# The flag of uncounted edges is made in the last block but one; block 1 is prepared four tiles sooner

## The chip, the cores and the metric

The kernel runs on one core of a Trainium2 chip. The metric is the device time of one execution in microseconds. A profile of one execution shows five engines: PE (matrix products), DVE (vector), ACT (scalar), POOL (GpSimd, which here issues indirect gathers) and SP (which here issues plain DMAs).

## The reference

A graph layer with 6250 nodes of 256 features, 206250 edges sorted by destination, and 16 relations:

```python
transformed = jnp.einsum('ni,rio->rno', h, weight)          # weight: 16 x 256 x 256
msg = transformed[rel_type, src] * norm
out = jax.ops.segment_sum(msg, dst, num_segments=h.shape[0])
x = _layernorm(x + out, axis=-1)
```

All in float32. `src` and `rel_type` are drawn at random; `dst` is sorted and each node has 33 edges in the mean.

## The kernel before, in words

The nodes are cut into NB = 49 blocks of 128 (the last has 106), and the edges into tiles of 128. The kernel first sums, per node and relation, the weighted source rows, and then multiplies by the weights:

- **Gather (POOL).** For each edge tile one indirect DMA fetches 128 rows of x into one of 40 buffers `rows` (L533). Block 0 has 35 tiles at fixed places. From block 1 on, a block has four parts of 32 nodes with up to 10 tiles each: 8 are fetched always, the ninth and tenth only where the data need them. A block's gathers wait for its index (`keys_made`, L564), and each run of five for PE to be done with the buffers (L545).
- **Spread (DVE, L752).** For each tile a 128 x (nodes x 16) matrix with the edge's weight at its node and relation. A ring of 11 buffers lies between DVE and PE.
- **Sum (PE, L952).** Two products for each tile and part (four records in the profile, as each float32 product has two) add into PSUM `ps_a`. ACT copies a finished part out (`a_hi`, L830), DVE takes the remainder (`a_lo`, L728).
- **Products (PE, L915, L917).** 32 pairs with the weights, one block behind, in between the sums; then DVE normalises (L706 to L718), yet one block later, and SP stores (L500, and L505, L506 for the last block).
- **Preparing a block.** SP loads its edges from a packed copy (L455, L456), ACT converts them (L799), PE transposes them (L899), ACT copies the result (L808), and DVE makes index and keys (`keys`, L672 to L699). DVE also adds the number of edges that fell into their windows to `total`, one count for each block (`blocks_counted`).
- **Finding the first edges.** Where the edges of a part begin is found on the chip during block 0: samples are compared (L602), counted (L870), rows of `dst` are gathered (L556) and compared (`seek_edge`, L613), turned by PE (`seek_turn`, L874), made into tables on DVE (`seek_table`, L622), spread by PE (`seek_counts`, L882) and copied (`seek_copy`, L638). The loads of SP for block 1 wait for `first_edges_ready` (L630), and on SP's queue the weights 2 to 15 stand behind them.
- **Weights.** 16 loads of 256 KB through two buffers; ACT rounds each (L841) and DVE takes the remainder (L741), at the tiles of block 0 that `WEIGHTS_AT` lists.

Each engine's stream is written out by hand, tile by tile: on DVE a tile has the weight's remainder, then the keys of a block that is prepared, then the seek step, then the spread, then a part's remainder. On ACT it is weight, convert, copy, evacuation. The constants at L158 to L163 say at which tile of block 0 a step stands.

**The end.** All counts are summed; if they differ from E, some edge was outside its window, and all engines run a general version of the kernel (`general_sync` and so on). Behind its last work PE multiplies `total` with ones (L971), DVE makes the flag (L782, L785), and then each engine loads the flag into a register (`uncounted`, L974 to L977) and branches. With these data the flag is 0 and the branch jumps over the general part to the end of the block, where each engine has a DRAIN and a barrier (L192). SP first waits for all stores (L507), and only then loads the flag.

Of the kernel before, what the change touches and what calls it, by code (L numbers as in the profile page):

```python
# [40 lines left out]
ALU = mybir.AluOpType  # L41
# [46 lines left out]
def build(nc, x, src, dst, rel, norm, weight, out):  # L88
    N, F = x.shape
    E = src.shape[0]  # L90
    R = weight.shape[0]
    KH = F // P
    NB = ceil(N / SB)
# [23 lines left out]
    FIRST_AT, TOTAL_AT = 16, 212  # L117
# [37 lines left out]

    SLOTS = 3
    CONVERT, TURN, COPY, KEYS = range(4)
    FIRST_PREPARE = (18, 20, 21, 23)  # L158
    SECOND_PREPARE = (1, 2, 4, 6)
    PREPARE = (18, 21, 26, 31)  # L160
    AHEAD = 2
    SEEK_ROW, SEEK_GATHER, SEEK_EDGE, SEEK_TURN, SEEK_TABLE, SEEK_COUNTS, SEEK_COPY = 2, 8, 10, 11, 12, 13, 14
    WEIGHTS_AT = {13 + n * 22 // R: n for n in range(R)}  # L163
    WEIGHTS_BEFORE = 2
    SURE = 8
    CONFIRM = 3
    PRODUCT_FROM = 6
    NORM_AT = 10

    def products_at(b, t):  # L170
        if b == NB - 1:
# [20 lines left out]
    with ExitStack() as ctx:  # L192
        def sb(name, shape, dt=F32):
            return ctx.enter_context(nc.sbuf_tensor(name, shape, dt))
# [6 lines left out]
        def sem(name):  # L201
            return ctx.enter_context(nc.semaphore(name))
# [5 lines left out]
        ones = sb("ones", [P, 1])  # L208
# [30 lines left out]
        total = sb("total", [P, 1])  # L239
# [17 lines left out]
        flag_f = sb("flag_f", [1, 1])  # L257
        flag_i = sb("flag_i", [1, 1], I32)
# [45 lines left out]
        ps_f = ps_m[:, 256:512]  # L304
# [65 lines left out]
        flag_steps = sem("flag_steps")  # L370
        blocks_counted = sem("blocks_counted")
        count_ended = sem("count_ended")
# [30 lines left out]
        def prepared(b, t, step):  # L403

            if b == 0:
                return [1] if t == FIRST_PREPARE[step] else []
            found = [2] if b == 1 and t == SECOND_PREPARE[step] else []
            if t == PREPARE[step] and 3 <= b + AHEAD < NB:
                found.append(b + AHEAD)
            return found  # L410
# [39 lines left out]
        def fast_sync(sp):  # L450
            def load_edges(b):

                for s in range(GROUPS):
                    n = GROUPS * (b - 1) + s
                    first = sp.value_load(first_i[0:1, n:n + 1], min_val=0, max_val=E)  # L455
                    sp.dma_start(raw[PT * s:PT * s + PT, :, :],  # L456
                                 packed[:, bass.ds(first, PART_EDGES)].rearrange("a (j p) -> j a p", p=P)).then_inc(
                                     edges_in, 16)

            def raw_left(b):  # L460

                sp.wait_ge(edges_converted, b)
                sp.wait_ge(edges_turned, b)

            def load_weights(n):
                if n >= 2:

                    sp.wait_ge(w_lower_made, n - 1)
                sp.dma_start(w_raw[:, n % 2, :, :], weight[n, :, :].rearrange("(k p) n -> p k n", p=P)).then_inc(
                    weights_in[n % 2], 16)  # L470

            sp.dma_start(direct_idx[:, :], src[0:DIRECT * P].rearrange("(j p) -> p j", p=P),
                         allow_slow_non_contiguous=True).then_inc(direct_idx_in, 16)
            for a, v in enumerate((src, dst, rel, norm_i)):
                sp.dma_start(raw[0:CT, a, :], v[0:CE].rearrange("(j p) -> j p", p=P)).then_inc(edges_in, 16)

            sp.dma_start(sample_i[0:SP, :], dst.rearrange("(p c e) -> p c e", c=SC, e=SROW)[:, :, 0],
                         allow_slow_non_contiguous=True).then_inc(samples_in, 16)
            sp.dma_start(xr[:, :], x[0:SB, :]).then_inc(own_rows_in, 16)
            for n in range(WEIGHTS_BEFORE):  # L480
                load_weights(n)

            sp.wait_ge(first_edges_ready, 1)
            sp.wait_ge(edges_packed, 8 * 16)
            raw_left(1)
            load_edges(1)
            for n in range(WEIGHTS_BEFORE, R):
                load_weights(n)
            raw_left(2)
            load_edges(2)  # L490
            raw_left(3)
            load_edges(3)
            for b in range(1, NB):
                if b + 3 < NB:
                    raw_left(b + 3)
                    load_edges(b + 3)

                sp.wait_ge(rows_normalised, b)
                rows_of = min(SB, N - b * SB)
                sp.dma_start(out[(b - 1) * SB:b * SB, :], z_out[:, :]).then_inc(rows_out, 16)  # L500
                sp.dma_start(xr[0:rows_of, :], x[b * SB:b * SB + rows_of, :]).then_inc(own_rows_in, 16)

            sp.wait_ge(rows_normalised, NB)
            EVEN = LAST // 16 * 16
            sp.dma_start(out[(NB - 1) * SB:N - LAST + EVEN, :], z_out[0:EVEN, :]).then_inc(rows_out, 16)  # L505
            sp.dma_start(out[N - LAST + EVEN:N, :], z_out[EVEN:LAST, :]).then_inc(rows_out, 16)  # L506
            sp.wait_ge(rows_out, (NB + 1) * 16)  # L507

        def fast_pool(pool):
            pool.memset(ident[:, :], 0.0).then_inc(constants_made, 1)  # L510
# [77 lines left out]
        def fast_vector(dve):  # L588
# [144 lines left out]
            def tile_block(b, sums, products, rows_):  # L733
                for t in range(length[b]):
                    n = start_of[b] + t
                    if sums:
                        if b == 0 and t in WEIGHTS_AT:
                            w = WEIGHTS_AT[t]

                            dve.wait_ge(w_upper_made, w + 1)  # L740
                            dve.tensor_tensor(w_parts[:, w, :, 1, :], w_raw[:, w % 2, :, :],  # L741
                                              w_parts[:, w, :, 0, :].bitcast(F32), ALU.subtract).then_inc(w_lower_made, 1)
                        for ahead in prepared(b, t, KEYS):
                            keys(ahead)
                        if b == 0 and t in seek:
                            seek[t]()
                        step = plan[b][t]
                        width = (step.end - step.first) * R

                        if n >= RING:  # L750
                            dve.wait_ge(tiles_summed, signals(n - RING))
                        dve.tensor_scalar(spread[:, n % RING, 0:width], iota[:, 0:width],  # L752
                                          key[:, b % SLOTS, step.column:step.column + 1],
                                          meta[:, b % SLOTS, 3, step.row:step.row + 1],
                                          ALU.is_equal, ALU.mult).then_inc(spreads_made, 1)
                    for part in evacuated_at.get(n - EVAC_LAG - 1, ()):
                        lower_part(part)
                    if rows_ and t == NORM_AT:
                        normalise(b)

            first_runs = runs([step.first * R for step in plan[0]])
            for base, t0, t1 in first_runs:
# [13 lines left out]
            seek = {SEEK_ROW: seek_row, SEEK_EDGE: seek_edge, SEEK_TABLE: seek_table, SEEK_COPY: seek_copy}  # L776
            blocks(dve, tile_block)

            dve.wait_ge(blocks_counted, NB)
            dve.sem_inc(count_ended, 1)  # L780
            dve.wait_ge(flag_steps, 1)
            dve.tensor_scalar(flag_f[:, :], ps_f[0:1, TOTAL_AT:TOTAL_AT + 1], float(E), None,  # L782
                              ALU.not_equal).then_inc(flag_steps, 1)
            dve.wait_ge(flag_steps, 2)
            dve.tensor_copy(flag_i[:, :], flag_f[:, :]).then_inc(flag_steps, 1)  # L785

        def runs(values):

# [3 lines left out]
        def fast_scalar(act):  # L792
# [41 lines left out]
            def tile_block(b, sums, products, rows_):  # L834
                for t in range(length[b]):
                    if sums:
                        if b == 0 and t in WEIGHTS_AT:
                            n = WEIGHTS_AT[t]

# [7 lines left out]
                    for part in evacuated_at.get(start_of[b] + t - EVAC_LAG, ()):  # L847
                        evacuate(part)
                    if rows_ and t == NORM_AT:
                        if b == 2:  # L850
# [11 lines left out]
        def fast_tensor(pe):  # L862
# [59 lines left out]
            def tile_block(b, sums, products, rows_):  # L922
                done, arrived = 0, set()
                for t in range(length[b]):
                    if sums:
                        n, step = start_of[b] + t, plan[b][t]
                        for ahead in prepared(b, t, TURN):
                            turn_edges(ahead)
                        if b == 0 and t == SEEK_TURN:
# [13 lines left out]
                        for h in range(KH):  # L943
# [4 lines left out]
                            for part, begin, stop in step.parts:  # L948
                                g, zero = part % GROUPS, (part % GROUPS) * GN
                                if begin < 0:  # L950
# [5 lines left out]
                                    start=opens[part] == n, stop=False, skip_group_check=True)  # L956
# [9 lines left out]
            turn_edges(0)  # L966
            seek_count()
            blocks(pe, tile_block)

            pe.wait_ge(count_ended, 1)  # L970
            pe.matmul(ps_f[0:1, TOTAL_AT:TOTAL_AT + 1], total[:, :], ones[:, :], start=True, stop=True).then_inc(  # L971
                flag_steps, 1)

        def uncounted(eng):  # L974

            eng.wait_ge(flag_steps, 3)
            return eng.value_load(flag_i[0:1, 0:1], min_val=0, max_val=1)  # L977
# [159 lines left out]

        @block.sync
        def _(sp):
            fast_sync(sp)  # L1140
            with sp.If(uncounted(sp) == 1):
                general_sync(sp)

        @block.gpsimd
# [41 lines left out]
```

## Time and profile before

| | us |
|---|---|
| median of 3 runs | 2064.54 (2063.78 to 2065.51) |
| the profiled execution | 2063.79 |
| its span | 2062.1 |
| PE busy | 1956.9 (95%), 11962 matmul records |
| POOL busy | 1536.0 (74%), 1618 gathers of rows and 2 of `dst` |
| DVE busy | 1272.3 (62%) |
| ACT busy | 273.4 (13%) |

Busy time is what an engine spends in its instructions; register operations, branches, semaphore waits and the issuing of DMAs aren't in it. The tables further down show single instructions or merged runs of them: start in us from the start of the span, length in us, engine, line, operation, tiles, and in brackets the idle time ahead of it with what ended it. "issue" is time in which an engine waited for nothing that the profile shows.

### The profile page before, as it was taken

The page shows a single profiled execution, that of the slowest core. Times are in us where ns is not written, and L with a number is a line of the kernel's source. Part 1 is how long each engine was busy: PE and PEld are TensorE (multiplying, and loading weights), DVE is VectorE, ACT ScalarE, POOL GpSimd, SP SyncE. Part 2 cuts the span into 40 slices and gives each one's busy share as a digit, 9 for nine tenths or more (in the row PEclk, how much of TensorE's full clock was granted, in tenths as well). Part 3 has the DMA queues.
Part 4 walks back from the last instruction along what each step waited for, and adds up shares of the span by engine and source line. Part 5 has one row for each costly group of instructions (what it writes and reads, how often), then busy time and mean ns, then how long its engine had stood idle before and what let it go on. Part 6 is the DMA issues. An engine that isn't in the chain of part 4 may idle for free.

```text
span 2062.1 us, 33712 instructions
## 1 busy us (share of the span) xinstructions
PE 1956.9 (95%) x11962; PEld 1817.7 (88%) x11962; DVE 1272.3 (62%) x3579; ACT 273.4 (13%) x557; POOL 1536.0 (74%) x1649
## 2 busy tenths in 40 slices
PE   6899999999999999999999999999999999999997
PEld 5799999898889889988888899888998999898886
DVE  5767666566656665666565666666666666666653
ACT  1211111111111111111111111111111111111110
POOL 7777777777777777777777777777777777777773
PEclk8999999999999999999999999999999999999999
DMA  6434433343434343334333433343333433433332
GB/s 210 138 112 117 115 113 117 113 114 114 117 112 113 114 118 113 113 113 118 113 113 113 118 113 114 113 118 113 114 112 115 116 113 112 117 115 114 110 111 64
DMA packets 107716, 239.01 MB, mean 116 GB/s; under 512 B 31226, under 2 KB 55642, under 8 KB 107482
## 3 DMA queue, kind: packets, MB, share of 16 engines
q0 software_dynamic: 77760, 212.43, 35.9%
q1 hardware_dynamic: 29342, 21.02, 3.5%
q10 hardware_dynamic: 440, 3.32, 0.4%
q8 instruction: 99, 1.62, 0.3%
q14 instruction: 75, 0.61, 0.1%
HBM read 230.23 MB, written 9.72 MB: 116 GB/s over the span
## 4 chain that ended last, share of the span: by engine, by line
PE 43%; POOL 31%; issue 14%; DMA 7%; DVE 2%; POOLq 2%; SPq 0%; ACT 0%
POOL rows L533 31%; PE ps_a L952 29%; PE ps_z L915 9%; DMA rows<-in_x,idx 7%; PE ps_z L917 4%; POOLq L575 1%; DVE spread L752 1%; DMA w_raw<-in_L_gnn_weight 0%; PE ps_m L899 0%; DVE a_lo L728 0%; SPq L455 0%; ACT a_hi L830 0%; DVE w_parts L741 0%; POOLq L576 0%; SPq L456 0%
## 5 line engine op out<-in xcount | busy, mean ns | idle before, releaser
L533 POOL DMA_INDIRECT rows<-in_x,idx x1614 | 1527.8, 947 | 494.9 <-issue 473.2
L952 PE MATMUL ps_a<-spread,rows 128*128 128x96 f32 (+7 forms) x8604 | 1602.1, 320 | 82.6 <-DMA rows<-in_x,idx 53.6
L952 PEld LDWEIGHTS ps_a<-spread,rows 128*128 128x128 f32 x8604 | 1311.8, 192 | 203.0 <-DVE spread L752 87.8
L752 DVE TENSOR_SCALAR spread<-ps_i,key,meta 128x96 f32<-128x96 f32 (+8 forms) x2141 | 812.8, 447 | 62.0 <-PE ps_a L952 62.0
L915 PE MATMUL ps_z<-w_parts,a_hi 128*128 128x512 f32 x1568 | 810.2, 518 | 1.0 <-DVE a_lo L728 1.0
L728 DVE TENSOR_TENSOR a_lo<-ps_a,a_hi 128x512 fp32r<-128x512 f32 x392 | 251.8, 684 | 636.8 <-ACT a_hi L830 636.8
L917 PE MATMUL ps_z<-w_parts,a_lo 128*128 128x256 f32 x1568 | 439.7, 280 | 0.0
L830 ACT ACTIVATE a_hi<-ps_a 128x512 fp32r<-128x512 f32 x392 | 212.3, 594 | 1176.0 <-PE ps_a L952 1176.0
L915 PEld LDWEIGHTS ps_z<-w_parts,a_hi 128*128 128x128 f32 x1568 | 299.4, 191 | 5.0 <-DVE a_lo L728 1.1
L917 PEld LDWEIGHTS ps_z<-w_parts,a_lo 128*128 128x128 f32 x1568 | 299.8, 191 | 1.8
L808 ACT ACTIVATE meta<-ps_m 128x160 f32<-128x160 f32 (+1 forms) x49 | 14.8, 303 | 349.7 <-PE ps_m L899 349.7
L696 DVE SCALAR_TENSOR_TENSOR key<-tile_no,tiles_of,key_all 128x10 f32<-128x10 f32 x192 | 44.2, 230 | 6.8
L854 ACT ACTIVATE z_std<-z_mv,eps_col 128x1 f32<-128x1 f32 x49 | 14.4, 295 | 205.2 <-DVE z_mv L712 205.2
L899 PEld LDWEIGHTS ps_m<-ident,raw_f 40*128 40x128 f32 (+1 forms) x147 | 12.9, 140 | 17.7 <-issue 16.5
L799 ACT ACTIVATE raw_f<-raw 40x384 f32<-40x384 int32 (+1 forms) x49 | 25.3, 516 | 5.7 <-DMA raw<-packed 3.6
L706 DVE TENSOR_TENSOR z_rows<-xr,ps_z 128x256 f32<-128x256 f32 x49 | 20.1, 411 | 9.0 <-PE ps_z L917 9.0
L899 PE MATMUL ps_m<-ident,raw_f 40*128 40x40 f32 (+1 forms) x147 | 18.6, 239 | 5.8 <-ACT raw_f L799 5.8
L718 DVE TENSOR_SCALAR z_rows<-z_rows,z_mv,z_rstd 128x256 f32<-128x256 f32 x49 | 21.7, 443 | 1.8
L710 DVE BATCH_NORM_STATS2 z_stat<-z_rows 128x6 f32<-128x256 f32 x49 | 21.0, 428 | 1.7
L708 DVE TENSOR_TENSOR z_rows<-z_rows,ps_z 128x256 f32<-128x256 f32 x49 | 20.6, 421 | 1.7
L714 DVE RECIPROCAL z_rstd<-z_std 128x1 f32<-128x1 f32 x49 | 8.0, 164 | 19.1 <-ACT z_std L854 19.1
L741 DVE TENSOR_TENSOR w_parts<-w_raw,w_parts 128x512 fp32r<-128x512 f32 x16 | 11.1, 691 | 11.9 <-ACT w_parts L841 11.9
(69 smaller groups left out, 152.8 us busy)
## 6 DMA issues: line engine op xcount, KB each, us to landing
rows<-in_x,idx POOLq DMA_INDIRECT x1614, 2.8
xr<-in_x SPq DMA_DIRECT2D x48, 128.0 KB
out<-z_rows SPq DMA_DIRECT2D x48, 128.0 KB
w_raw<-in_L_gnn_weight SPq DMA_DIRECT2D x16, 256.0 KB, 3.3
raw<-packed SPq DMA_DIRECT2D x192, 20.0 KB
packed<-in_src ACTq DMA_DIRECT2D x1, 805.7 KB, 5.7
packed<-in_dst ACTq DMA_DIRECT2D x1, 805.7 KB, 7.2
packed<-in_edge_type ACTq DMA_DIRECT2D x1, 805.7 KB, 9.1
```

The source lines that it names most:

```text
L533: pool.indirect_dma_start(rows[:, row, :], None, x, bass.IndirectOffsetOnAxis(ap=index, axis=0)).then_inc(arrived, 16)
L696: key_done(dve.scalar_tensor_tensor(out=key[:, k, PT * s:PT * s + PT], in0=tile_no[:, :], scalar=tiles_of[:, n:n + 1], in1=key_all[:, PT * ...
L710: dve.bn_stats(z_stat[:, :], z[:, :]).then_inc(variance_steps, 1)
L718: dve.tensor_scalar(z_out[:, :], z[:, :], z_mv[:, 0:1], z_rstd[:, :], ALU.subtract, ALU.mult).then_inc(rows_normalised, 1)
L728: dve.tensor_tensor(a_lo[:, b % 2, h, :, at_g], ps_a[:, g % OPEN, h, 0:nodes * R].rearrange("p (n r) -> p r n", r=R), a_hi[:, b % 2, h, :, ...
L752: dve.tensor_scalar(spread[:, n % RING, 0:width], iota[:, 0:width], key[:, b % SLOTS, step.column:step.column + 1], meta[:, b % SLOTS, 3, ...
L799: act.activation(raw_f[0:C, :, :], raw[0:C, 0:3, :], ACT.Copy).then_inc(edges_converted, 1)
L830: act.activation(a_hi[:, b % 2, h, :, g * GN:g * GN + nodes], ps_a[:, g % OPEN, h, 0:nodes * R].rearrange("p (n r) -> p r n", r=R), ACT.Co ...
L899: ins = pe.transpose(ps_m[:, a * C:(a + 1) * C], v, ident[0:C, 0:C])
L915: pe.matmul(zk, a_hi[:, ak, h, r, :], w_parts[:, r, h, :, :].rearrange("p a f -> p (a f)"), start=n == 0, stop=False, skip_group_check=True)
L917: ins = pe.matmul(zk[:, 0:F], a_lo[:, ak, h, r, :], w_parts[:, r, h, 0, :], start=False, stop=n == KH * R - 1, skip_group_check=True)
L952: ins = pe.matmul(ps_a[:, g % OPEN, h, (begin - zero) * R:(stop - zero) * R], rows[:, step.row, h * P:(h + 1) * P], spread[:, n % RING, (b ...
```

## The change

It does three things. The flag's steps move into block 47, the last but one: DVE reports the count's end at tile 12, PE multiplies ahead of tile 14, DVE makes the flag at tile 18. SP loads the flag ahead of its wait for the stores. And the preparation of block 1 moves from tiles 18, 20, 21, 23 of block 0 to tiles 14, 15, 16, 17, with the seek steps 1 to 2 tiles sooner and the weights from tile 12 on.

```diff
-    FIRST_PREPARE = (18, 20, 21, 23)
+    FIRST_PREPARE = (14, 15, 16, 17)
-    SEEK_ROW, SEEK_GATHER, SEEK_EDGE, SEEK_TURN, SEEK_TABLE, SEEK_COUNTS, SEEK_COPY = 2, 8, 10, 11, 12, 13, 14
-    WEIGHTS_AT = {13 + n * 22 // R: n for n in range(R)}
+    SEEK_ROW, SEEK_GATHER, SEEK_EDGE, SEEK_TURN, SEEK_TABLE, SEEK_COUNTS, SEEK_COPY = 2, 8, 10, 9, 11, 12, 13
+    WEIGHTS_AT = {12 + n * 23 // R: n for n in range(R)}
+    ENDED_AT, TOTAL_STEP, FLAG_AT = 12, 14, 18
...
             sp.dma_start(out[N - LAST + EVEN:N, :], z_out[EVEN:LAST, :]).then_inc(rows_out, 16)
+            flag = uncounted(sp)
             sp.wait_ge(rows_out, (NB + 1) * 16)
+            return flag
...
+                    if b == NB - 2 and t == ENDED_AT:
+                        dve.wait_ge(blocks_counted, NB)
+                        dve.sem_inc(count_ended, 1)
+                    if b == NB - 2 and t == FLAG_AT:
+                        dve.wait_ge(flag_steps, 1)
+                        dve.tensor_scalar(flag_f[:, :], ps_f[0:1, TOTAL_AT:TOTAL_AT + 1], float(E), None,
+                                          ALU.not_equal).then_inc(flag_steps, 1)
+                        dve.wait_ge(flag_steps, 2)
+                        dve.tensor_copy(flag_i[:, :], flag_f[:, :]).then_inc(flag_steps, 1)
...
             blocks(dve, tile_block)
-            dve.wait_ge(blocks_counted, NB)
-            dve.sem_inc(count_ended, 1)
-            dve.wait_ge(flag_steps, 1)
-            dve.tensor_scalar(flag_f[:, :], ps_f[0:1, TOTAL_AT:TOTAL_AT + 1], float(E), None,
-                              ALU.not_equal).then_inc(flag_steps, 1)
-            dve.wait_ge(flag_steps, 2)
-            dve.tensor_copy(flag_i[:, :], flag_f[:, :]).then_inc(flag_steps, 1)
...
+                        if b == NB - 2 and t == TOTAL_STEP:
+                            pe.wait_ge(count_ended, 1)
+                            pe.matmul(ps_f[0:1, TOTAL_AT:TOTAL_AT + 1], total[:, :], ones[:, :], start=True,
+                                      stop=True).then_inc(flag_steps, 1)
...
             blocks(pe, tile_block)
-            pe.wait_ge(count_ended, 1)
-            pe.matmul(ps_f[0:1, TOTAL_AT:TOTAL_AT + 1], total[:, :], ones[:, :], start=True, stop=True).then_inc(
-                flag_steps, 1)
...
-            fast_sync(sp)
-            with sp.If(uncounted(sp) == 1):
+            flag = fast_sync(sp)
+            with sp.If(flag == 1):
                 general_sync(sp)
```

The other four engines still load the flag behind their own last work. With the old list the weights 0 to 4 stood at tiles 13, 14, 15, 17, 18; with the new one they stand at 12, 13, 14, 16, 17.

## Rows read from the trace of the kernel before

**Rows 1.** Waits: engine, line, waited for: us in total, times, longest us.

```profile
POOL rows L533 <- issue: 474.3, 1547, 3.5
...
PE ps_a L952 <- DMA rows<-in_x,idx: 53.6, 91, 2.0
...
POOL rows L533 <- PE ps_a L952: 21.6, 71, 0.3
...
ACT raw_f L799 <- DMA raw<-packed: 3.6, 1, 3.6
```

**Rows 2.** Timeline of POOL: start us, us, engine, line, operation, count.

```profile
48.92 0.95 POOL L533 DMA_INDIRECT rows<-in_x,idx  x1 [0.30 <-issue]
53.35 0.94 POOL L533 DMA_INDIRECT rows<-in_x,idx  x1 [3.49 <-issue]
...
2032.52 0.95 POOL L533 DMA_INDIRECT rows<-in_x,idx  x1 [0.30 <-issue]
```

**Rows 3.** Windows: stretch, busy PE, PEld, DVE, ACT, POOL; clock, DMA share, GB/s.

```profile
310.00:330.00 20.00, 20.00 (x127) 18.79 (x127) 13.57 (x34) 3.54 (x8) 15.13 (x17) 1.00 0.40 120
...
1800.00:2000.00 200.00, 191.31 (x1170) 176.89 (x1169) 122.46 (x330) 24.94 (x51) 151.25 (x161) 1.00 0.39 114
```

**Rows 4.** Timeline of PE, DVE and SP's issues at the end.

```profile
1999.19 1.05 PE L952 MATMUL ps_a<-spread,rows 128*128 128x240 f32 x4 [1.39 <-DMA rows<-in_x,idx]
...
2027.70 9.60 PE L952 MATMUL ps_a<-spread,rows 128*128 128x96 f32 x68
...
2051.80 0.41 DVE L718 TENSOR_SCALAR z_rows<-z_rows,z_mv,z_rstd 128x256 f32<-128x256 f32 x1
...
2052.62 0.36 SPq L506 DMA_DIRECT2D out<-z_rows  x1
```

**Rows 5.** Instructions of L192: count, duration ns min/median/max, first and last start.

```profile
L192 POOLq DRAIN  x1: 8650/8650/8650, 2053.2 to 2053.2; - x1
...
L192 SPq DRAIN  x1: 58/58/58, 2055.3 to 2055.3; - x1
```

**Rows 6.** Timeline of DVE during block 0.

```profile
24.67 0.16 DVE L619 SCALAR_TENSOR_TENSOR first_edge<-hit_row,hit_cnt 96x2 f32<-96x2 f32 x1
...
29.36 0.37 DVE L630 TENSOR_SCALAR first_i<-rows 1x192 int32<-1x192 f32 x1
...
43.26 0.69 DVE L741 TENSOR_TENSOR w_parts<-w_raw,w_parts 128x512 fp32r<-128x512 f32 x1 [1.56 <-ACT w_parts L841]
...
52.41 0.17 DVE L678 CAST idx<-meta 128x40 int32<-128x40 f32 x1
```

**Rows 7.** Timeline of PE and of SP's issues during block 0.

```profile
20.59 7.62 PE L952 MATMUL ps_a<-spread,rows 128*128 128x160 f32 x40 [1.00 <-DMA rows<-in_x,idx]
28.05 0.33 PE L879 MATMUL ps_m<-ident,first_edge 96*1 96x96 f32 x2
...
30.75 4.26 SPq L456 DMA_DIRECT2D raw<-packed  x4
```

**Rows 8.** Timeline of PE, POOL and DVE late in block 0.

```profile
72.03 2.15 PE L952 MATMUL ps_a<-spread,rows 128*128 128x128 f32 x16 [1.01 <-DVE spread L752]
...
60.03 1.38 POOL L533 DMA_INDIRECT rows<-in_x,idx  x1 [0.30 <-issue]
...
59.90 0.69 DVE L741 TENSOR_TENSOR w_parts<-w_raw,w_parts 128x512 fp32r<-128x512 f32 x1 [1.91 <-ACT w_parts L841]
```

**Rows 9.** Timeline of PE and DVE in block 47 (tile 14, tile 18, tile 17).

```profile
1972.60 0.87 PE L952 MATMUL ps_a<-spread,rows 128*128 128x208 f32 x4
...
1977.37 1.70 PE L952 MATMUL ps_a<-spread,rows 128*128 128x240 f32 x8 [0.29 <-DMA rows<-in_x,idx]
...
1972.92 2.21 DVE L752 TENSOR_SCALAR spread<-ps_i,key,meta 128x224 f32<-128x224 f32 x6
```

**Rows 10.** Instructions of L977 and L1141 on SP: count, duration ns, first and last start.

```profile
L977 SPq TENSOR_LOAD <-flag_i x1: 446/446/446, 2054.1 to 2054.1; - x1
...
L1141 SPq COMPARE_BRANCH  x1: 53/53/53, 2054.8 to 2054.8; - x1
```

## The prediction

> **What bounds the kernel now.** I read the waits first, because the busy shares mislead: PE shows 95% and POOL 74%, yet POOL sets the pace. POOL's wait rows say that it idled 0.3 us before nearly each gather and 3.5 us before one, and never longer than 0.3 us for PE to free a buffer [rows 1]. The timeline then shows which one: gathers 35 (the last of block 0) and 36 (the first of block 1) stand at 48.92 and 53.35 [rows 2]. From 53.35 to the last gather at 2032.52 there are 1582 steps (1618 gathers, 35 of them in block 0), so one takes 1979.17 / 1582 = 1.251 us, which is the issue pitch of neighbouring gathers. In 1979 us there is no second hole. PE is the follower: it waited 91 times for gathered rows [rows 1] and was busy 191.31 of 200 us in a late window, while between 310 and 330, still working off its late start, it was busy throughout [rows 3]. Its own pace is thus some 4.3% quicker than POOL's. The last wait of PE for a gathered row is at 1999.19; behind it PE runs by itself to the end of the sums and through the last products, then come the normalising and the two stores [rows 4]. The span doesn't end there. POOL's DRAIN at the block's end starts at 2053.2 and takes 8.65 us; SP's is over by 2055.4, and the span ends at 2062.1 [rows 5]. So the run is a start of 49 us, one hole, 1583 gathers at 1.25 us, a PE tail, and a POOL drain behind it all.
>
> **Part 1, block 1 prepared sooner.** The hole lies between the last gather of block 0 and the index of block 1, which DVE writes at 52.41 [rows 6]. What goes ahead:
> - PE transposes the first edges ahead of tile 9 and not 11. The records of tiles 4 to 10 start at 20.59: 40 of them in 7.5 us (three tiles have two parts, so eight records each), and 28 stand ahead of tile 9, so PE gets there at about 20.6 + 28 x 0.187 = 25.9; DVE has the operand at 24.67 + 0.16 = 24.83. The transposes move from 28.05 to 25.9, 2.15 us [rows 6, 7].
> - The table on DVE follows, so L630 moves from 29.36 to 27.2 and SP's four edge loads from 30.75 to 28.6 [rows 6, 7]; the first weight load behind them on SP moves as much. DVE pays with the spread of tile 11 behind the table (up to 0.5 us for PE in block 0), which POOL doesn't wait for.
> - Convert, transposes, copy and keys stand at tiles 14, 15, 16, 17. On DVE, weights 0 to 4 then stand ahead of the keys; weight 4 was at 43.26, and goes to about 41.1 with the 2.15 us [rows 6]. The index is then written at about 42. ACT's convert stands right behind weight 2, PE's transposes at tile 15, both done by then.
> POOL needs the index by 48.92 + 1.25 = 50.17. It is there 8 us early, so the hole shrinks from 3.49 to 0.30: **3.19 us**. Whether the index comes at 42 or 49 is the same.
>
> What could be late next: the buffers. Block 1's row 30 needs PE's tile 34 of block 0. POOL gets to it 24 gathers behind 50.2, at 80; PE was through that tile by about 73.5 [rows 8]. PE starts block 1 at most 3.2 us behind where POOL's shift would want it and takes back 4.3% of its time, so it has caught up after 3.2 / 0.043 = 75 us more; there are some 1900. The gain arrives in full at the end.
>
> Unknown in this part is the price of a gather itself. The one at 60.03 took 1.38 us and not 0.95, right under a weight subtraction on DVE at 59.90 [rows 8]; four such long ones lie between 50 and 71, together about 1.15 us, one of 1.14 at 31. Bounds: all long ones gone, -1.3 us; three more of 0.43, +1.3. I take zero, as 16 subtractions stay and only their partners change. The Trainium skill (SBUF — State Buffer, Who interferes with whom) says that tensor_tensor takes only the read side of the pair that DVE shares with GpSimd, so that it should not hold up descriptor generation; the long gather beside L741 speaks rather against it, and by the rule this term would be zero too.
>
> **Part 2, the flag.** In block 47 DVE waits at tile 12 for all counts (made in block 46), PE adds one product of ones ahead of tile 14, DVE waits for it at tile 18 and makes two 1x1 operations. Behind DVE's wait stand the spreads of tiles 18 and on. In the trace PE was at tile 14 at 1972.60, and DVE came out of its subtraction to tile 17 at 1972.92 + 0.1, so the wait is nearly over on arrival; two operations of 0.14 us and their semaphores cost about 0.4 us of DVE, and tile 18 wanted its spread only 4.4 us later (that PE record, at 1977.37, waited for rows). PE's product costs 0.2 us and is taken back at 1999.19, where PE waited 1.39 us for rows [rows 4, 9]. On the path: **0**; without that cover 0.2 + 0.4.
>
> At the end the flag is there before anyone asks. POOL reads it behind its last gather (2032.52 + 0.95) and starts its DRAIN near 2034 instead of 2053.2, in the old trace's times; 8.65 us later, at 2043, it is over, under PE's last products. SP reads the flag while its stores travel. So the end is now SP's: the stores had landed by 2054.1 (start of SP's load of the flag), then the branch 0.05, the gap from branch to DRAIN 2055.3 - 2054.85 = 0.45, the DRAIN 0.06 [rows 5, 10]: 2054.66. From the last DRAIN's end to the end of the span it was 2062.1 - 2061.85 = 0.25, so 2054.9. **Gain 7.2 us.** Of it, SP's reading ahead of its wait is 0.65 to 0.7 (2054.1 to 2054.8); the rest is POOL's drain. DVE is next: it went from load to DRAIN in 1.5 us and could be there at 2053.75, 0.9 us before SP.
>
> Here a rule speaks against the change. The row shows a DRAIN of 8650 ns on POOL and 58 ns on SP [rows 5]. The Trainium skill (VectorE: DVE Perf Modes, The DRAIN you can't avoid) has such boilerplate drains at a constant 12 ns or so on all five engines. If an empty drain were that cheap here too, the 8.65 us would be a wait for something else, which may not move; that is rival 1.
>
> **The sum.** 3.19 + 7.2 = 10.4 us. The profiled execution took 2063.79 (span 2062.1 and 1.7 around it): 2053.4. It lies 0.75 below the median of the runs, 2064.54, so the forecast for the median is **2054.1**. Its own range, with the bounds of part 1, a store that lands 0.5 us later or sooner, and the scatter of 0.9 us of the runs: 2052.3 to 2056.3.
>
> **The rivals.**
> 1. *POOL's drain is tied to the end of the run.* If it waits for something that the others do last (the stores, DVE's last writes), it stays some 8 us behind them. For: it ends 7.8 us after the stores landed, and POOL's last gather was long in by then. Against: at its start, 2053.2, nothing of POOL's is open, and the stores land within 1 us of that, so a drain that waited for them would have been over. Only part 1 counts: 2064.5 - 3.2 = 2061.3, which is no change. 8%.
> 2. *The hole stays.* The keys are at tile 17 but come late, because they wait for a weight or for the edges, or PE takes over as the bound. For: DVE waits for ACT and a load before each weight. Against: 8 us of slack. Part 2 alone: 2064.5 - 7.2 = 2057.3. 6%.
> 3. *Slower.* ACT runs in order, and its convert at tile 14 now waits for the edges of block 1 in front of weights 3 to 15. In block 1 the same wait took 3.6 us [rows 1]. A held ACT holds every weight and the keys. It costs POOL only beyond 8 us; to turn 10.4 us of gain into a loss of 4.1 it must be held 8 + 10.4 + 4.1 = 22.5 us. Time then: 2068.7. 2%.
> 4. *Both at once or better:* the long gathers go and the stores land sooner, below 2052.3. 3%.
> The forecast's case has the other 81%.
>
> **Chances.** A measurement of this kernel tells 0.2%, 4.1 us, from no change. Faster: forecast, rivals 2 and 4, 90%. Same: rival 1, 8%. Slower: rival 3, 2%. The range takes in rival 2 with its scatter: 2052.3 to 2058.3, which leaves out 13%.
>
> **What would show it.** POOL's gap before gather 36 at 0.30 and the gather near 50.2; DVE's index for block 1 at about 42; last gather at about 2029.3; POOL's DRAIN starting near 2031 with about 8.65 us; SP's DRAIN as the last of all, some 0.6 us after the stores; span about 2051.7. Wrong if POOL's DRAIN ends close to the end of the span however early it starts, if a gap of over 1 us appears in the gathers anywhere, or if PE waits at tile 14 or 18 of block 47.

## The result, and the profile after

The changed kernel takes 2054.86 us (median of 6 runs, 2054.05 to 2055.22), the kernel before beside it 2065.03. The ratio is 0.9951 with a 95% interval of 0.9938 to 0.9964: 10.2 us less. Forecast: 2054.1, 10.4 us less, with a range of 2052.3 to 2058.3. Three profiled executions further down (flag_only, sp_reads_last, sp_again) issued their gathers every 1.253 to 1.255 us and not every 1.250, from the first to the last, which makes them 4 to 6 us longer; why isn't known, and of those I use only the stretches at either end.

The page of the changed kernel has the same busy times as before, in a span that is 9.8 us shorter:

```profile
span 2052.3 us, 33711 instructions
...
PE 1955.5 (95%) x11962; PEld 1814.0 (88%) x11962; DVE 1271.3 (62%) x3579; ACT 273.4 (13%) x557; POOL 1536.4 (75%) x1649
```

So no work went away. What went is idle time, at two places. The first is the hole in POOL's gathers of [rows 1, 2]. The waits of the changed kernel (engine, line, waited for: us in total, times, longest us) have no gap of POOL over 0.3 us any more, and the timeline shows gather 36 in step behind gather 35:

```profile
POOL rows L536 <- issue: 474.0, 1556, 0.3
```

```profile
48.77 0.94 POOL L536 DMA_INDIRECT rows<-in_x,idx  x1 [0.30 <-issue]
50.02 0.95 POOL L536 DMA_INDIRECT rows<-in_x,idx  x1 [0.30 <-issue]
51.27 1.40 POOL L536 DMA_INDIRECT rows<-in_x,idx  x1 [0.30 <-issue]
...
2029.76 0.95 POOL L536 DMA_INDIRECT rows<-in_x,idx  x1 [0.30 <-issue]
```

What made it so stands on PE, SP and DVE. The timeline of the changed kernel shows PE's transposes of the first edges at 26.56 (28.05 before), SP's edge loads at 29.14 (30.75) and the index of block 1 at 43.16 (52.41), 6.9 us ahead of the gather that reads it [rows 6, 7]:

```profile
26.56 0.33 PE L885 MATMUL ps_m<-ident,first_edge 96*1 96x96 f32 x2
...
29.14 4.28 SPq L457 DMA_DIRECT2D raw<-packed  x4
...
43.16 0.31 DVE L681 CAST idx<-meta 128x40 int32<-128x40 f32 x1
```

The second place is the end. Here are the drains of L193 (L192 before), then SP's last store and its load of the flag (count, duration ns min/median/max, first and last start):

```profile
L193 POOLq DRAIN  x1: 22142/22142/22142, 2017.2 to 2017.2; - x1
...
L193 SPq DRAIN  x1: 58/58/58, 2052.1 to 2052.1; - x1
```

```profile
2050.07 0.36 SPq L507 DMA_DIRECT2D out<-z_rows  x1
```

```profile
L983 POOLq TENSOR_LOAD <-flag_i x1: 302/302/302, 2016.5 to 2016.5; - x1
...
L983 SPq TENSOR_LOAD <-flag_i x1: 511/511/511, 2050.5 to 2050.5; - x1
...
L1147 SPq COMPARE_BRANCH  x1: 53/53/53, 2051.6 to 2051.6; - x1
```

POOL's drain is over at 2017.2 + 22.14 = 2039.3, under PE's last products, where before it ended at 2061.85 and closed the span [rows 5]. Now SP is the last. From the end of the stores' issue to the end of the span it was 2062.1 - 2052.98 = 9.1 us [rows 4]; it is 2052.3 - 2050.43 = 1.9. That is 7.2 us at the end. The stores themselves are issued at 2050.07 and not 2052.62, 2.55 us sooner. Together 9.8.

### The profile page after: what moved, and what is told of

Read it like the earlier page. It is cut to its first block, busy times and chain, and to the rows that moved or that the text cites. A ratio compares the mean times of both kernels' runs of the same rounds, so it can differ in the third digit from the quotient of the medians.

```text
span 2052.3 us, 33711 instructions
## 1 busy us (share of the span) xinstructions
PE 1955.5 (95%) x11962; PEld 1814.0 (88%) x11962; DVE 1271.3 (62%) x3579; ACT 273.4 (13%) x557; POOL 1536.4 (75%) x1649
## 4 chain that ended last, share of the span: by engine, by line
PE 36%; POOL 36%; issue 17%; DMA 7%; DVE 2%; POOLq 2%; SPq 0%; ACT 0%
POOL rows L536 36%; PE ps_a L962 24%; PE ps_z L921 7%; DMA rows<-in_x,idx 5%; PE ps_z L923 4%; POOLq L578 1%; DMA w_raw<-in_L_gnn_weight 1%; DVE spread L765 1%; DMA rows<-in_x,direct_idx 1%; PE ps_m L905 0%; DVE a_lo L731 0%; SPq L456 0%; DVE w_parts L754 0%; POOLq L579 0%; ACT w_parts L847 0%
```

## The experiments

The theory: POOL's gathers set the pace, so a hole in them counts one for one; and at the end POOL's drain is the long wait, whatever the others do. The rivals: the drain follows the end of the run, PE takes over, or it is another part of the change that pays.

**One part alone: the preparation.** The kernel before with this and nothing else:

```diff
-    FIRST_PREPARE = (18, 20, 21, 23)
+    FIRST_PREPARE = (14, 15, 16, 17)
...
-    SEEK_ROW, SEEK_GATHER, SEEK_EDGE, SEEK_TURN, SEEK_TABLE, SEEK_COUNTS, SEEK_COPY = 2, 8, 10, 11, 12, 13, 14
-    WEIGHTS_AT = {13 + n * 22 // R: n for n in range(R)}
+    SEEK_ROW, SEEK_GATHER, SEEK_EDGE, SEEK_TURN, SEEK_TABLE, SEEK_COUNTS, SEEK_COPY = 2, 8, 10, 9, 11, 12, 13
+    WEIGHTS_AT = {12 + n * 23 // R: n for n in range(R)}
```

> The kernel before with the new places of block 1's preparation alone; the flag stays at the end. Theory (a hole in POOL's gathers closes, and all that follows moves with them): no gap over 0.4 us in the gathers, last gather near 2029.8, drain of POOL 8.65 us at the end as before, time 2.5 to 3.2 us below the kernel before. Rival (the two parts need each other, as PE takes over the pace): under 1 us.

Measured: 2061.70 (11 runs, 2061.05 to 2062.06) beside 2064.51, ratio 0.9987 (0.9978 to 0.9996), 2.8 us less. No gap, and POOL's drain is at the end with 8650 ns as before. The last gather is at 2030.57, 1.95 us sooner than in the profile before and not the 2.7 expected: the hole is gone, but the long gathers of block 0 and 1 (below) take back a part. In its timeline gather 36 follows in step:

```profile
49.49 0.95 POOL L533 DMA_INDIRECT rows<-in_x,idx  x1 [0.30 <-issue]
50.74 1.28 POOL L533 DMA_INDIRECT rows<-in_x,idx  x1 [0.30 <-issue]
```

The part pays alone, so PE doesn't take over, and the rival that the two parts need each other is out.

**The other part alone: the flag.**

```diff
-    FIRST_PREPARE = (14, 15, 16, 17)
+    FIRST_PREPARE = (18, 20, 21, 23)
...
-    WEIGHTS_AT = {12 + n * 23 // R: n for n in range(R)}
+    WEIGHTS_AT = {13 + n * 22 // R: n for n in range(R)}
```

(with the seek steps put back too)

> The changed kernel with block 1's preparation put back to its old places. Theory (POOL's drain leaves the end of the run, and SP reads the flag under its stores): the gap of 3.5 us before gather 36 is back, POOL's drain starts 13 us or more before the last gather runs and ends 8.6 us behind it, near 2042; from the stores' issue to the end 1.9 us and not 9.1; time 7.2 us below the kernel before. Rival (part of the 7.2 us came with the shift of the gathers): under 6.

Measured: 2058.54 (7 runs, but 2057.04 to 2063.46) beside 2064.51. That is 6.0 us less by the medians and 6.4 by the ratio, 0.9969 (0.9958 to 0.9981), with an interval from 3.9 to 8.7. The scatter is too wide to weigh 7.2 against the rival's "under 6" by time, and 6.0 doesn't exclude it. The profile (one of the three named above) decides: it has the hole again, 3.24 us ahead of gather 36 at 54.19, and from the end of the stores' issue to the end 2061.7 - 2059.78 = 1.9 us against 9.1. Each measured against the kernel before beside it, the change less the preparation alone leaves 10.2 - 2.8 = 7.4. So the end's 7.2 us belong to the flag and not to the shift of the gathers.

**Whose drain: one more on POOL, in the kernel before.**

```diff
             fast_pool(pool)
+            pool.drain()
             with pool.If(uncounted(pool) == 1):
```

> The kernel before with one more DRAIN on POOL, right behind its last gather and ahead of its wait for the flag. Theory A (a drain of POOL costs a fixed 8.65 us whenever it is asked for): the added one takes 8.65 us or more, beside PE's tail, and the one at the end again 8.65; the time doesn't change. Theory B (the 8.65 us is paid once for what the gathers left open, whoever asks first): the added one ends 8.6 us behind the last gather, the last one takes under 0.2 us, and the time falls by about 6.5 us (SP's path of 1 us from the flag is then the end).

Measured: 2057.06 beside 2065.82, 8.8 us less, in one run each, so the size is read from the profile. The added drain (L1147) and the two of the end:

```profile
2032.15 0.95 POOL L533 DMA_INDIRECT rows<-in_x,idx  x1 [0.30 <-issue]
```

```profile
L1147 POOLq DRAIN  x1: 22870/22870/22870, 2018.9 to 2018.9; - x1
```

```profile
L192 POOLq DRAIN  x1: 47/47/47, 2052.9 to 2052.9; - x1
...
L192 SPq DRAIN  x1: 58/58/58, 2055.1 to 2055.1; - x1
```

The last gather is over at 2033.10, the added drain at 2041.77, 8.67 behind it, and the drain at the end takes 47 ns. So theory B holds: behind the gathers the first drain of POOL costs some 8.65 us, once. It doesn't hang on the end of the run. Nor is it a wait for the last gathers to land: in the kernel before, the drain began 19.7 us behind the last gather, with all sums over their rows done on PE by 2037.3, and still took 8650 ns [rows 2, 4, 5]. With one line, and the flag still made at the very end, the time from the stores' issue to the end is 2055.3 - 2052.73 = 2.6 us and not 9.1: 6.5 less, as theory B has it. So POOL's part of the gain doesn't need the flag to be made sooner; the change gets it because POOL no longer stands waiting for the flag ahead of its drain.

**How early is early enough.** The changed kernel with POOL's read of the flag held back, in two doses:

```diff
             fast_pool(pool)
+            pool.wait_ge(rows_normalised, NB)
```

> The changed kernel, but POOL waits for the last block to be normalised before it reads the flag; nothing else moves. Theory (the tail's gain is POOL's drain alone, and the other engines' early flag is worth nothing but SP's 0.7): POOL's drain starts near 2050.4 and ends near 2059.1, span about 2059.3, 7.0 us above the changed kernel. Rival (it is the flag of all engines): under 3 us above.

and the same with `NB - 1`:

> The changed kernel, but POOL waits for the last block but one to be normalised (near 2037.9) before it reads the flag. Theory: the drain starts near 2038.7, ends near 2047.4, under SP's end at 2052.2, and the time is that of the changed kernel within 0.5 us. Rival (an early drain helps in proportion to how early it is): about half of the 7 us is lost.

Measured: late, 2062.76, span 2061.0, POOL's drain from 2052.2, 8650 ns, thus again the last to end, and 2061.0 - 2052.17 = 8.8 us from the stores to the end. Mid, 2054.44, span 2052.7, its drain also 8650 ns but from 2039.1, and 1.86 us from the stores to the end.

```profile
L193 POOLq DRAIN  x1: 8650/8650/8650, 2052.2 to 2052.2; - x1
...
L193 SPq DRAIN  x1: 59/59/59, 2053.9 to 2053.9; - x1
```

```profile
L193 POOLq DRAIN  x1: 8650/8650/8650, 2039.1 to 2039.1; - x1
...
L193 SPq DRAIN  x1: 59/59/59, 2052.5 to 2052.5; - x1
```

All engines but POOL had their flag in both. POOL's drain alone brings back 8.8 - 1.9 = 6.9 us. The rival of a gain in proportion is out: with the drain 13.4 us ahead of SP's nothing is lost, although it starts 22 us later than in the changed kernel. That the limit lies where the drain's 8.65 us end together with SP's is worked out from these, not measured by a dose near it.

**SP's reading ahead.**

```diff
-            flag = uncounted(sp)
             sp.wait_ge(rows_out, (NB + 1) * 16)
-            return flag
+            return uncounted(sp)
```

> The changed kernel, but SP loads the flag behind its wait for the stores. Theory: the load, the register step and the check lie bare again, 0.65 to 0.7 us, and the time is that much above the changed kernel's. Rival (most of the tail's gain is SP's reading ahead and not POOL's drain): 3 us or more above it.

> The changed kernel with SP's load of the flag behind its wait for the stores, once more, now beside the changed kernel itself. The first trace has the load, the register step and the check bare behind the stores: 2.7 us from their issue to the end and not 1.9. Theory: 0.7 to 0.9 us above the changed kernel. Rival (something else in the barrier hides it): under 0.3.

Measured: 2054.80 (5 runs) in the first set, and in the second 2055.25 beside 2054.91 for the changed kernel (below), +0.34 with runs of each that differ by 1 us and more: by time this is open between 0 and 1. The traces (the other two of the three named above) show it: from the stores to the end 2.7 and 2.6 us against 1.9 and 2.0 in the two profiles of the changed kernel, 0.6 to 0.8 more. The load behind the stores, in the second trace:

```profile
L982 SPq TENSOR_LOAD <-flag_i x1: 442/442/442, 2057.3 to 2057.3; - x1
...
L982 SPq SEQ_ASSERT  x1: 18/18/18, 2058.0 to 2058.0; - x1
```

The rival of 3 us is out.

> The changed kernel itself, beside the other three of this set on the same chip, as their measure. Expected: 10 us below the kernel before.

Measured: 2054.91 (5 runs), ratio 0.9954 (0.9940 to 0.9967).

**Where in block 0.** The changed kernel with the preparation between the old and the new places:

```diff
-    FIRST_PREPARE = (14, 15, 16, 17)
+    FIRST_PREPARE = (16, 18, 19, 21)
```

> The changed kernel with block 1's preparation at tiles 16, 18, 19, 21 and not 14 to 17. Theory (only whether the index comes ahead of the need at about 49 us counts): the keys come with the weight of tile 20, at 48 to 50, and the hole is between 0 and 1.5 us; the time stays within 1.5 us of the changed kernel. Rival (the gain is graded with the place): the hole is half of the 3.2 us or more, and the time 1.6 us or more higher.

Measured: 2054.81 in one run, the same as the changed kernel. The index comes at 48.82, and gather 36 follows in step:

```profile
48.82 0.18 DVE L681 CAST idx<-meta 128x40 int32<-128x40 f32 x1
```

```profile
49.55 0.95 POOL L536 DMA_INDIRECT rows<-in_x,idx  x1 [0.30 <-issue]
50.80 0.95 POOL L536 DMA_INDIRECT rows<-in_x,idx  x1 [0.30 <-issue]
```

The index is 5.7 us later than in the changed kernel, and there is no hole: once it is there in time, sooner brings nothing.

**A hole put in, and the drain's price early on.** The changed kernel with a drain of POOL between block 0 and block 1:

```diff
             gather_first()
+            pool.drain()
             pool.wait_ge(tile_counts_ready, 1)
```

> The changed kernel with one more DRAIN on POOL, behind the 35 gathers of block 0 and ahead of block 1. Theory A (a drain behind any gathers costs a fixed 8.6 us): it ends 8.6 us behind gather 35, so the first gather of block 1 comes near 59, 9 us late, and the last one comes 8.5 to 9 us late too, since POOL has the pace and nothing gives the hole back; the final drain again ends 8.6 us behind the last gather. Theory B (the cost grows with the number of gathers since the last drain): under 1 us here, nothing moves. Theory C (POOL isn't the pace): the hole is there, but the end moves by less than half of it.

Measured: 2058.62, span 2056.9, one run. The timeline around the hole, the last gather, and the added drain:

```profile
49.58 0.94 POOL L536 DMA_INDIRECT rows<-in_x,idx  x1 [0.30 <-issue]
55.67 0.95 POOL L536 DMA_INDIRECT rows<-in_x,idx  x1 [5.15 <-issue]
...
2034.65 0.95 POOL L536 DMA_INDIRECT rows<-in_x,idx  x1 [0.30 <-issue]
```

```profile
L587 POOLq DRAIN  x1: 19222/19222/19222, 35.6 to 35.6; - x1
```

The hole is 5.15 - 0.30 = 4.85 us. Against the changed kernel run beside it, gather 36 is 4.12 late (55.67 against 51.55), the last gather 3.80 (2034.65 against 2030.85) and the end 3.7 (2056.9 against 2053.2). So theory C falls: what a hole moves at gather 36 is still there 1980 us later, to 0.3 us. The 0.3 are themselves a difference of long gathers (fewer here, next experiment) and of one gap of 0.97 us at 1426.93, which this run and two others of the profiled ones (flag_only, pool_late) have between 1423 and 1431 and the rest haven't. Theories A and B of the drain both missed the size. Behind 37 gathers (35 of rows, 2 of `dst`) it ended 35.6 + 19.22 - 50.52 = 4.3 us after the last of them, neither 8.65 nor under 1. The final drain in the same run, behind 1583 more, has 8.65 us again (2022.2 + 22.05 - 2035.60).

**The long gathers.** The unknown term of part 1. ACT also copies each weight to PSUM, and DVE takes the remainder from there:

```diff
                             act.activation(w_parts[:, n, :, 0, :], w_raw[:, n % 2, :, :], ACT.Copy).then_inc(
                                 w_upper_made, 1)
+                            if n >= 2:
+                                act.wait_ge(w_lower_made, n - 1)
+                            act.activation(ps_z[:, n % 2, :].rearrange("p (k f) -> p k f", k=KH), w_raw[:, n % 2, :, :],
+                                           ACT.Copy).then_inc(w_upper_made, 1)
...
-                            dve.wait_ge(w_upper_made, w + 1)
-                            dve.tensor_tensor(w_parts[:, w, :, 1, :], w_raw[:, w % 2, :, :],
+                            dve.wait_ge(w_upper_made, 2 * w + 2)
+                            dve.tensor_tensor(w_parts[:, w, :, 1, :], ps_z[:, w % 2, :].rearrange("p (k f) -> p k f", k=KH),
```

> The changed kernel, but the remainder of each weight is taken from a copy in PSUM, which ACT makes (16 more copies of 0.6 us on ACT), so that DVE's subtraction reads one operand of SBUF and not two. In both traces a gather that starts during such a subtraction ends late by the overlap less 0.13 us (six gathers, together 1.9 us after the change). Theory (two inputs in SBUF hold up the gather's read of its index): the six long gathers are gone, the last gather comes 1.5 to 1.9 us sooner, and so does the end. Rival (any big DVE operation, or the load of the weights by DMA, stretches them): as many long gathers as before, and no gain. Second rival (ACT's copies delay the weights and PE's first products): block 1's products start later than 79, without moving the end, as PE has 1900 us to catch up.

> The changed kernel with the weights' remainder taken from PSUM, once more, now beside the changed kernel itself. The first run had no gather over 1.0 us after the start and a last gather 2.3 us sooner. Theory (two SBUF inputs on DVE stretch a gather that starts beside them): 1.9 to 2.8 us below the changed kernel. Rival (that chip was the quicker one): under 1 us below.

Measured: 2052.10 (5 runs, 2051.72 to 2052.29; ratio to the kernel before 0.9941, 0.9928 to 0.9955) and 2052.00 (5 runs, 2051.58 to 2052.62; ratio 0.9938, 0.9925 to 0.9952), the latter beside 2054.91 for the changed kernel, whose quickest run of all, 2053.99, is above the slowest of these ten. That is 2.9 us below the changed kernel and 12.4 and 13.0 below the kernel before, the quickest version here. DVE's subtraction takes as long as ever, and the gathers beside it keep their 0.95:

```profile
29.88 0.95 POOL L536 DMA_INDIRECT rows<-in_x,idx  x1 [0.30 <-issue]
...
47.39 0.95 POOL L536 DMA_INDIRECT rows<-in_x,idx  x1 [0.30 <-issue]
```

```profile
29.76 0.67 DVE L754 TENSOR_TENSOR w_parts<-ps_z,w_parts 128x512 fp32r<-128x512 f32 x1
...
47.16 0.67 DVE L754 TENSOR_TENSOR w_parts<-ps_z,w_parts 128x512 fp32r<-128x512 f32 x1
```

Both gathers start with a subtraction under way, 0.55 and 0.44 us ahead of its end; with both operands in SBUF they would have taken 1.37 and 1.26 us, by the rule worked out in the next section. The rival that any big operation of DVE stretches them is out by the changed kernel's own profile too: `a_lo` is a subtraction of the same shape and length that has always had one operand in PSUM, and none of the 151 gathers that started over one of those is long. One of them:

```profile
65.39 0.95 POOL L536 DMA_INDIRECT rows<-in_x,idx  x1 [0.30 <-issue]
```

```profile
65.12 1.28 DVE L731 TENSOR_TENSOR a_lo<-ps_a,a_hi 128x512 fp32r<-128x512 f32 x2
```

From gather 36 to the last it now takes 1977.52 us, 1.2500 each, where it was 1979.74 after the change and 1979.17 before. The rival of a quicker chip is out by the runs beside each other. The rival of late weights came in part: ACT's copies delay them, the sums from tile 33 of block 0 on start at 72.45 and not 68.70, and the end doesn't feel it.

## Why the prediction was right, step by step

**POOL is the pace.** Right. A hole taken out gave 2.8 us alone, one put in came through at the end to 0.3 us, and taking the excess off the long gathers alone gave 2.9.

**Part 1, 3.19 us.** The mechanism held, and the hole shrank to 0.30 exactly as forecast, with gather 36 at 50.02 (forecast 50.17). The seek steps gained less: `first_edge` was made at 25.73, 0.9 later than in the old trace, so PE's transposes came at 26.56 and not 25.9, and the index at 43.16 and not 42. With 7 us of slack this costs nothing, as the run with the later places shows. The prediction has POOL need the index by 50.17; in the rows of before, gather 36 started 0.94 us behind the start of the index's write (52.41, 53.35), so the need is some 0.9 us earlier, which the slack covers as well.

What reached the last gather was 2.76 us, not 3.19. The term that was mis-sized is the long gathers, for which I took zero within -1.3 and +1.3. There were four between 50 and 71 before, together 1.17 us over 0.95, and six after, together 1.9. In the changed kernel, two of each, POOL and DVE:

```profile
59.58 1.39 POOL L536 DMA_INDIRECT rows<-in_x,idx  x1 [0.30 <-issue]
...
66.64 1.18 POOL L536 DMA_INDIRECT rows<-in_x,idx  x1 [0.30 <-issue]
```

```profile
59.46 0.69 DVE L754 TENSOR_TENSOR w_parts<-w_raw,w_parts 128x512 fp32r<-128x512 f32 x1 [0.82 <-ACT w_parts L847]
...
66.31 0.69 DVE L754 TENSOR_TENSOR w_parts<-w_raw,w_parts 128x512 fp32r<-128x512 f32 x1
```

The first subtraction ends at 60.15, 0.57 behind the start of the gather, which is 0.44 too long; the second at 67.00, 0.36 behind, and the gather 0.23 too long. In each case it is the overlap less 0.13 us. All six of the changed kernel and the five of [rows 8] and around it fit to 0.02 us, and so do all 79 such gathers in the twelve profiles with both operands in SBUF: those where the subtraction had begun at least 0.05 us before the gather and still ran 0.13 us into it. So the gather waits for a subtraction that was there first. It isn't enough that the two overlap. Where they began within some 0.1 us of each other (26 cases), 19 gathers kept their 0.95 us, and where a subtraction began up to 0.04 us ahead of such a gather it was the subtraction that took longer, up to 0.76 us and not 0.69. One pair from the kernel before:

```profile
64.21 0.95 POOL L533 DMA_INDIRECT rows<-in_x,idx  x1 [0.30 <-issue]
```

```profile
64.19 0.75 DVE L741 TENSOR_TENSOR w_parts<-w_raw,w_parts 128x512 fp32r<-128x512 f32 x1 [0.81 <-ACT w_parts L841]
```

The other 7 gathers of the 26, all between 27 and 33 us, were held, up to 1.61 us long; what sets them apart isn't known. Which gathers are hit is a matter of how the two sequences fall: the two profiles of the changed kernel have 2.0 and 3.2 us of such excess between 20 and 71, without any change to the code. "I take zero, as 16 subtractions stay and only their partners change" was a fair centre, with bounds that held. How much of the hole's 3.19 us arrives is then in part luck: in the second profile of the changed kernel the last gather is at 2030.85, 1.67 us sooner than before and not 2.76.

A last 0.2 us went in the tail: the 32 pairs of products of the last block took 11.57 us from 2035.52 on, against 11.36, at the same granted clock of 1.00. The change isn't the cause. The second profile of the changed kernel has 11.36 again, and the kernel before with one more drain has 11.56: of the profiled executions some have the one and some the other, whatever the edit. Why stays open.

**Part 2, on the path 0.** Right. PE's added product ran at 1969.9 in block 47 (L935) after an idle 0.2 us, DVE's two operations at 1970.57 and 1970.73 without a wait, and PE's last wait for rows came at 1996.05, 3.1 us sooner than before.

**The end, 7.2 us.** Right in the sum, 7.2, and in the share of SP's reading ahead (0.65 to 0.7 forecast, 0.6 to 0.8 in the traces). That POOL's drain costs the same 8.65 us wherever it stands had one row for it, the one at the end, and no run of the kind; the added drains show it behind all 1618 gathers, and also that it isn't a constant of the instruction (4.3 us behind 37 gathers). One detail was wrong: POOL's drain was to start near 2031 with 8.65 us. It started at 2017.2 and lasted 22.14, since POOL's sequencer came to it 12.5 us before the last gather started, and the drain's time includes the gathers still ahead of it. Its end, 8.65 us behind the last gather's, is what I had reckoned. The Trainium skill (VectorE: DVE Perf Modes, The DRAIN you can't avoid) has the drains of the runtime's preamble and postamble at about 12 ns. Whether those at the end of this kernel's block are of that kind no run shows; in the kernel before they took 8 to 72 ns on the other engines and 8650 ns on POOL, behind its gathers, and 47 ns on POOL where it had drained once already.

**Rival 1**, the drain tied to the end, fell by the trace of the changed kernel, by the added drain and by the two doses. What spoke for it, that POOL's last gather was long over at 2053.2, holds just as well for a cost that is due whenever POOL first drains; no row of before could tell the two apart. **Rival 2** (hole stays) and **rival 3** (ACT held by the edges) didn't come: ACT's wait for the edges ahead of weight 3 was none, the load had landed while it waited 8.1 us for weight 2. The slower rival's wait in block 1 grew from 3.6 to 4.5 us, without effect.

**The total.** By the profiled executions 9.8 us against the forecast's 10.4: 0.4 less from the gathers, 0.2 less from the tail. By the medians 10.2 us. Two numbers of the prediction don't come out of its own terms. The forecast's own range is said to hold the bounds of 1.3, the store's 0.5 and the scatter of 0.9; they add up to 2.7 either way, 2051.4 to 2056.8, and not to 2052.3 to 2056.3. And rival 1's 2061.3 is put down as no change, since 4.1 us was to be the least that can be told; the preparation alone, at 2.8 us less, was clear of no change (0.9978 to 0.9996 in 11 runs). The measured 2054.86 lies inside either range.

## What to carry to other kernels

Ask of an engine that issues gathers at a fixed pitch only two things: is there a hole in the row of its issues, and what does it do behind the last one. Both come out of one engine's timeline, and both were found here without touching the engine that is 95% busy. A drain at the end is an instruction like others: see how long it is, and have its engine reach it while others still work; here one line behind the last gather was enough for most of it. Preparation for such an engine is worth nothing beyond being there in time, so put it where it is safely ahead and stop there. And a small term that was put at zero deserves its own row: the long gathers were worth 2.9 us, as much as the hole.

## What the runs showed of the hardware that I had not expected

- The first drain of POOL behind its 1618 gathers ends 8.65 us behind the last of them, or takes 8.65 us from its own start if that is later, even 19.7 us later; it takes 47 ns when POOL has drained since. Behind 37 gathers it was 4.3 us, and behind the 1583 after those 8.65 again. What it does in that time, and how it grows between, is open.
- POOL's sequencer ran 13 us ahead of its gathers: it read the flag at 2016.5 with the last gather starting at 2029.76, eleven gathers at 1.25 us.
- A gather that starts while DVE is already subtracting two operands in SBUF ends 0.82 us behind the end of the subtraction (all 79 in twelve profiles); with one of the operands in PSUM it keeps its 0.95 us. The prediction drew on the Trainium skill (SBUF — State Buffer, Who interferes with whom) for the half that says tensor_tensor leaves descriptor generation alone. The same section says that with both inputs in SBUF it contends with GpSimd's reads, and that half is the one that the runs bear out; that the read is that of the gather's index is my guess.
- Two operands in SBUF aren't the only case. The gather at 354.54 of the kernel before took 1.07 us, with the last step of the normalising under way, a `tensor_scalar` whose one tensor operand lies in SBUF, and it too ends 0.82 us behind it. Three more gathers of that profile, of 1.01 to 1.02 us, fit in the same way, and two that started over such a step were not held.

```profile
354.54 1.07 POOL L533 DMA_INDIRECT rows<-in_x,idx  x1 [0.30 <-issue]
```

```profile
354.38 0.41 DVE L718 TENSOR_SCALAR z_rows<-z_rows,z_mv,z_rstd 128x256 f32<-128x256 f32 x1
```
